# Expert rows scattered in expert order and read back by transposing DMAs, with the shared hidden product computed ahead of the experts' one

## The edit

The shared hidden product comes first, the gates and the routing run beside it, and the experts' hidden product second. Each hidden row is scattered to its two slots in DRAM as soon as it exists, by GpSimd. The list of row numbers is gone, and with it the gathers, the turns on TensorE and the copies out of PSUM: SyncE fetches each tile of 128 slots by one transposing DMA into one of four buffers, two in flight. Both DRAM tensors are filled with zeros earlier (17 MB and 7.6 MB), because slots that no row fills are read too. Three shared output tiles are put between the experts' hidden product and the first expert tile; seven stay behind the loop. Results are stored by SyncE from four buffers, and only as many as there are tiles, rounded up to pairs. Weights of the later experts are loaded by GpSimd's queue. The diff, cut to its core (left out: the hidden products' loops, which trade places, and declarations):

```diff
-U_EIN, U_SIN, U_EXP = 4, 8, 12
-U_SOUT = U_EXP + 2 * EXP
-UNITS = U_SOUT + 2
+U_SIN, U_EIN, U_SOUT, U_EXP = 4, 8, 12, 14
+UNITS = U_EXP + 2 * EXP
+SLOT = [0, 1, 2, 3, 4, 5, 6, 7, 0, 1, 2, 3, 4, 5] + [(6, 7, 0, 1, 2, 3)[k % 6] for k in range(2 * EXP)]
+SP_UNITS = U_EXP + 4
 
 TOPK = 2
 ST = 128
 
 NT = (TOPK * NODES - EXP) // ST + EXP + 1
-NG = NT + 1
 PACK = NT
+NBUF = 4
+COVER = 3
...
-        hg = [mscr[:, 2048 + 1024 * z:3072 + 1024 * z].bitcast(F16) for z in range(2)]
-        ysc = big[:, 0:2048].bitcast(F32)
-        hrow = [big[0:P, 2048 * (z + 1):2048 * (z + 2)] for z in range(2)]
+        hrow = [mscr[0:P, 2048 + 1024 * z:3072 + 1024 * z].bitcast(F16) for z in range(2)]
         xflat = xT[:, :, :, :].rearrange("p s c n -> p (s c n)")
-        hgT = xflat[:, 0:2 * ROWW].rearrange("p (z s j n) -> p z s j n", z=2, s=2, j=J)
-        yb = xflat[:, 2 * ROWW:2 * ROWW + 2 * DIM].bitcast(F32)
-        yg = [xflat[0:P, 2 * ROWW + 2 * DIM * (k + 1):2 * ROWW + 2 * DIM * (k + 2)].bitcast(F32) for k in range(4)]
+        hgT = mscr[:, 0:NBUF * ROWW // 2].bitcast(F16)
+        yb = xflat[:, 0:2 * NBUF * DIM].bitcast(F32).rearrange("p (z d) -> p z d", z=NBUF)
+        yg = [xflat[0:P, 2 * DIM * (NBUF + k):2 * DIM * (NBUF + k + 1)].bitcast(F32) for k in range(4)]
...
-        h_rows = nc.dram_tensor("h_rows", (NODES, ROWW), F16).ap()
+        h_rows = nc.dram_tensor("h_rows", ((NT + 5) * ST, ROWW), F16).ap()
         y_rows = nc.dram_tensor("y_rows", ((NT + 1) * ST, DIM), F32).ap()
-        tok_of = nc.dram_tensor("tok_of", (NG * ST, 1), I32).ap()
...
+            def fetch(i, z):
+                sp.dma_start_transpose(hgT[:, bass.ds((i % NBUF) * ROWW, ROWW)].rearrange("p (j n) -> p j n", n=ST),
+                                       h_rows[bass.ds(i * ST, ST), :]).then_inc(t_in[z], 16)
+
+            def landed(z, n):
+                sp.wait_ge(t_in[z], 16 * n)
+                sp.nop().then_inc(S["t_rdy"], 1)
+
+            def store(i, z):
+                sp.dma_start(y_rows[bass.ds(i * ST, ST), :].unsqueeze(1), yb[:, bass.ds(i % NBUF, 1), :]).then_inc(y_st[z], 16)
+
+            sp.nop().then_inc(S["y_free"], NBUF)
+            sp.wait_ge(S["etab_rdy"], 1)
+            total = borders(sp)[EXP - 1]
+            pairs = sp.snap((total + 3) // 2)
+            sp.wait_ge(S["h_in"], 1)
+            fetch(0, 0)
+            fetch(1, 1)
+            for i in range(4):
+                landed(i % 2, i // 2 + 1)
+                if i >= 2:
+                    sp.wait_ge(S["me_mm"], i - 1)
+                fetch(i + 2, i % 2)
+                if i >= 2:
+                    sp.wait_ge(S["y_cp"], i - 1 + 2)
+                    store(i - 2, i % 2)
+            with sp.Fori(2, pairs) as p:
+                for z in range(2):
+                    landed(z, p + 1)
+                    sp.wait_ge(S["me_mm"], p * 2 + (z - 1))
+                    fetch(p * 2 + (z + 2), z)
+                    sp.wait_ge(S["y_cp"], p * 2 + (z + 1))
+                    sp.wait_ge(y_st[z], 16 * (p - 1))
+                    sp.nop().then_inc(S["y_free"], 1)
+                    store(p * 2 + (z - 2), z)
+            for z in range(2):
+                sp.wait_ge(y_st[z], 16 * ((total + 1) // 2))
+            sp.nop().then_inc(S["y_all"], 1)
+            for z in range(2):
+                sp.wait_ge(t_in[z], 16 * (pairs + 1))
             for t in range(TILES):
-                sp.wait_ge(S["so_add"], t + 1)
+                sp.wait_ge(S["row_done"], t + 1)
...
-                g.dma_start(h_rows[t * P:(t + 1) * P, :], hrow[t % 2]).then_inc(hr_st[t % 2], 16)
-
-
-            pool.wait_ge(S["slots_rdy"], 2)
-            pool.wait_ge(S["tok_zero"], 2)
-            pool.wait_ge(S["y_st"], 16)
-
-            def gather(i):
-                g.indirect_dma_start(hg[i % 2], None, h_rows, bass.IndirectOffsetOnAxis(ap=tokidx[:, i:i + 1], axis=0)
-                                     ).then_inc(g_in[i % 2], 16)
-
-            def gathered(i):
-                pool.wait_ge(g_in[i % 2], 16 * (i // 2 + 1))
-                pool.nop().then_inc(S["g_rdy"], 1)
-
-
-            n = 0
-            for t0, nt in GROUPS:
-                c0, w = t0 * P, nt * P
-                for j in range(J):
-                    pool.wait_ge(S["h_h"], n + 1)
-                    g.tensor_tensor(hT[:, 1, j, c0:c0 + w], mscr[:, 1024 + 512 * (n % 2):1024 + 512 * (n % 2) + w],
-                                    hT[:, 0, j, c0:c0 + w], ALU.subtract).then_inc(S["h_rdy"], 1)
-                    for m in (2 * n, 2 * n + 1) if n < TILES else ():
-                        k, t = m % TOPK, m // TOPK
-                        g.indirect_dma_start(tok_of, bass.IndirectOffsetOnAxis(ap=sloti[:, 1, k, t:t + 1], axis=0),
-                                             tokid[:, t:t + 1], None).then_inc(S["tok_put"], 16)
-                    if n == TILES + 1:
-                        pool.wait_ge(S["tok_put"], 16 * TOPK * TILES)
-                        g.dma_start(tokidx[:, :], tok_of.rearrange("(p i) o -> p (i o)", p=128)).then_inc(S["tok_ld"], 16)
-                    if n == TILES + 2:
-                        pool.wait_ge(S["tok_ld"], 16)
-                        for z in range(2):
-                            pool.wait_ge(hr_st[z], 16 * (TILES // 2))
-                        gather(0)
-                        gather(1)
-                    n += 1
-            gathered(0)
-            for i in range(1, NG):
-                if i + 1 < NG:
-                    pool.wait_ge(S["turned"], i)
-                    gather(i + 1)
-                gathered(i)
-            pool.nop().then_inc(S["g_rdy"], 1)
-
-            pool.wait_ge(S["y_st"], 16 * (NT + 2))
+                for k in range(TOPK):
+                    g.indirect_dma_start(h_rows, bass.IndirectOffsetOnAxis(ap=sloti[:, k, t:t + 1], axis=0), hrow[t % 2],
+                                         None).then_inc(hr_st[t % 2], 16)
+            for z in range(2):
+                pool.wait_ge(hr_st[z], 16 * TOPK * (TILES // 2))
+            pool.nop().then_inc(S["h_in"], 1)
+            for u in range(SP_UNITS, UNITS):
+                pool.wait_ge(S["w_rdy"], u - NSTG + 1)
+                g.dma_start(stg[:, u % NSTG, :], a["units"][u]).then_inc(late_in[u % NSTG], 16)
+
+            pool.wait_ge(S["y_all"], 1)
...
+            act.wait_ge(S["z_rdy"], 1)
+            act.dma_start(h_rows.rearrange("(p t) (q d) -> p (t q) d", p=ST, d=DIM),
+                          zrow[:, :].unsqueeze(1).to_broadcast([ST, (NT + 5) * (ROWW // DIM), DIM])).then_inc(S["h_zero"], 16)
+
+            act.dma_start(y_rows.rearrange("(p t) (q d) -> p (t q) d", p=ST, q=2),
+                          zrow[:, :].bitcast(F32).unsqueeze(1).to_broadcast([ST, 2 * (NT + 1), DIM // 2])).then_inc(S["h_zero"], 16)
...
-            def high(i):
-                act.wait_ge(S["turned"], i + 1)
-                s.activation(hgT[:, bass.ds(i % 2, 1), 0].rearrange("p z j n -> p (z j) n"), turned[0], ACT.Copy).then_inc(S["hg_h"], 1)
+                if t in EIN_LATER:
+                    unit(U_SOUT + EIN_LATER.index(t))
+                if t == 0:
+                    act.wait_ge(S["etab_rdy"], 1)
+                    ends = borders(act)
+                    total = ends[EXP - 1]
+
 
             def result(i):
-                act.wait_ge(S["me_mm"], i)
-                act.wait_ge(S["y_st"], 16 * i)
-                s.activation(yb.unsqueeze(1), PS[:, bass.ds((i + 1) % 2, 1), :], ACT.Copy).then_inc(S["y_cp"], 1)
-                act.wait_ge(S["y_cp"], i)
-                act.dma_start(y_rows[bass.ds((i - 1) * ST, ST), :], yb).then_inc(S["y_st"], 16)
-
-            act.wait_ge(S["turned"], 1)
-            s.activation(hgT[:, 0, 0], turned[0], ACT.Copy).then_inc(S["hg_h"], 1)
-            act.wait_ge(S["turned"], 2)
-            s.activation(hgT[:, 1, 0], turned[0], ACT.Copy).then_inc(S["hg_h"], 1)
-            unit(U_EXP + 4)
-            unit(U_EXP + 5)
+                act.wait_ge(S["me_mm"], i + 1)
+                act.wait_ge(S["y_free"], i + 1)
+                s.activation(yb[:, bass.ds(i % NBUF, 1), :], PS[:, bass.ds(i % 2, 1), :], ACT.Copy).then_inc(S["y_cp"], 1)
+
+            act.nop().then_inc(S["y_cp"], 2)
+            for u in range(U_EXP + 2, U_EXP + 6):
+                unit(u)
             for e in range(EXP):
-                with act.Fori(1 if e == 0 else ends[e - 1], ends[e]) as i:
+                with act.Fori(0 if e == 0 else ends[e - 1], ends[e]) as i:
                     result(i)
-                    high(i + 1)
                 for u in late_units(e):
                     unit(u)
-            result(total)
-
-            with act.Fori(total, NT + 1) as i:
-                act.dma_start(y_rows[bass.ds(i * ST, ST), :], yb).then_inc(S["y_st"], 16)
...
+                dve.wait_ge(S["h_zero"], 32)
...
-            dve.wait_ge(S["turned"], 1)
-            v.tensor_copy(hgT[:, 0, 1], turned[1]).then_inc(S["hg_l"], 1)
-            dve.wait_ge(S["turned"], 2)
 ```

(212 more changed lines are left out.)

197 lines of the change are left out of this document (69 added, 128 removed).

## The computation

```python
flat = layernorm(layernorm(x))                       # (1250, 512), scale and bias in the second
h_shared = swiglu(flat @ shared_in_w.T)              # (1250, 1024)
out_shared = h_shared @ shared_out_w.T + shared_out_b
# gates: one group of two, then the top 2 of its 4 experts, weights topv
h_expert = swiglu(flat @ expert_in_w.T)              # one product for all experts
routed = cnt @ expert_out_bias
for e in range(8):
    routed += comb[:, e:e+1] * (h_expert @ expert_out_weight[e].T)
x = x + out_shared + routed
```

## Where the time went without the edit

| | us |
|---|---|
| median of 3 runs | 725.55 (723.16 to 731.2) |
| span of the profiled execution | 723.8 |
| TensorE products busy | 702.0 (97%) |
| VectorE busy | 386.8 (53%) |
| ScalarE busy | 262.1 (36%) |
| GpSimd busy | 172.3 (24%) |
| granted TensorE clock | 0.9 or more in every slice |
| DMA | 73.90 MB, mean 102 GB/s |

### Its profile

The page is one execution under the profiler, slowest core; times in us unless marked ns, Lnnn a source line. Parts: engine busy times, 40 slices in busy tenths (PEclk is TensorE's granted clock), DMA queues, the critical chain, the costliest instruction groups (busy, mean ns, idle before and its releaser), DMA issues.

```text
span 723.8 us, 12090 instructions
## 1 busy us (share of the span) xinstructions
PE 702.0 (97%) x4382; PEld 434.3 (60%) x4382; DVE 386.8 (53%) x735; ACT 262.1 (36%) x386; POOL 172.3 (24%) x170
## 2 busy tenths in 40 slices
PE   6979999999999999999999999999899999999998
PEld 6646677775676556665766544447655555555554
DVE  5886678966577577865345512222336532531164
ACT  3853233325732322365344223333435352622000
POOL 4250000000070000023223257732222112212462
PEclk9999999999999999999999999999999999999999
DMA  9200003000121330012234212231176847744674
GB/s 247 107 1 1 1 2 117 2 8 8 63 84 60 110 123 1 0 30 58 88 115 125 84 23 59 60 118 59 59 247 212 314 170 246 247 131 140 204 210 150
DMA packets 24416, 73.90 MB, mean 102 GB/s; under 512 B 7058, under 2 KB 7404, under 8 KB 20273
## 3 DMA queue, kind: packets, MB, share of 16 engines
q1 hardware_dynamic: 8607, 39.74, 16.2%
q0 software_dynamic: 10768, 25.52, 12.1%
q10 hardware_dynamic: 4994, 8.01, 3.0%
HBM read 57.90 MB, written 15.31 MB: 101 GB/s over the span
## 4 chain that ended last, share of the span: by engine, by line
PE 86%; DVE 7%; ACT 3%; issue 2%; DMA 1%; POOL 0%; SPq 0%; DVEq 0%; POOLq 0%
PE banks L1356 66%; PE banks L1405 7%; PE banks L1716 4%; PE banks L1393 3%; PE banks L1587 1%; PE banks L1379 1%; DVE st L771 1%; DMA x<-in_x 1%; PE banks L1596 1%; PE banks L1420 1%; ACT big L616 1%; PE banks L1386 1%; PE banks L1559 1%; DVE x L1137 1%; PE banks L1761 0%
## 5 line engine op out<-in xcount | busy, mean ns | idle before, releaser
L1356 PE MATMUL banks<-W,xT 128*125 128x512 f16 (+1 forms) x1392 | 315.1, 381 | 4.4 <-ACT big L472 2.0
L1356 PEld LDWEIGHTS banks<-W,xT 128*125 128x125 f16 (+2 forms) x1392 | 165.4, 121 | 128.0 <-issue 8.0
L1356 PE MATMUL banks<-xT,W 128*128 128x500 f16 (+1 forms) x720 | 128.1, 339 | 0.4 <-DVE xn L1163 0.4
L1356 PEld LDWEIGHTS banks<-xT,W 128*128 128x128 f16 x720 | 69.9, 97 | 56.5 <-issue 0.7
L748 DVE SCALAR_TENSOR_TENSOR W<-stg,W 128x2048 f16<-128x2048 f32 x30 | 68.5, 2304 | 47.6 <-ACT W L438 47.6
L1356 PE MATMUL banks<-W,big 128*125 128x512 f16 x360 | 81.5, 381 | 0.0
L1356 PEld LDWEIGHTS banks<-W,big 128*125 128x125 f16 x360 | 48.4, 137 | 29.2 <-issue 2.3
L369 POOL TENSOR_TENSOR big<-xn,big 125x512 f16<-125x512 f32 x20 | 23.5, 1173 | 170.4 <-ACT big L631 170.4
L380 POOL DMA_INDIRECT xn<-h_rows,tokidx x29 | 34.1, 1175 | 124.5 <-PE banks L1716 108.6
L1326 DVE CAST xT<-banks 128x1024 f32 x22 | 26.9, 1223 | 61.0 <-PE banks L1716 61.0
L438 ACT ACTIVATE W<-stg 128x2048 f16<-128x2048 f32 x30 | 56.3, 1902 | 0.0
(11 more groups left out here) (324 smaller groups left out, 786.9 us busy)
## 6 DMA issues: line engine op xcount, KB each, us to landing
stg<-in_units SPq DMA_DIRECT2D x30, 1024.0 KB, 5.2
y_rows<-xT ACTq DMA_DIRECT2D x29, 256.0 KB, 5.5
h_rows<-big POOLq DMA_DIRECT2D x10, 500.0 KB, 3.6
out_x<-x SPq DMA_DIRECT2D x10, 224.0 KB
stg<-in_wqkT SPq DMA_DIRECT2D x2, 1024.0 KB, 11.1
x<-in_x SPq DMA_DIRECT2D x2, 896.0 KB
xn<-h_rows,tokidx POOLq DMA_INDIRECT x29, 5.6
x<-in_x SPq DMA_DIRECT2D x1, 448.0 KB
```

The source lines that it names most:

```text
L1356: ins = te.matmul(dst, lhs(sl, c), rhs(sr, c), start=(first and c == 0 and k == 0), stop=(last and c == n - 1 and k == 2))
```

## On the chip

The kernel now needs 5.2% more time.

The changed kernel takes 773.88 us (median of 6 runs, 763.3 to 786.67), the kernel before 725.46 us (median of 6). The ratio is 1.052, with a 95% interval of 1.048 to 1.057.

A forecast was written before the change was run, and what follows sets the result against it. TensorE was taken to bound the kernel through loop and tail, and the gathers the changed tail: 663.5 - 27 + 17 = 653.5, then + 15 + 35 = 703.5, with 1.8 us more 705 us; 8 in 10 between 690 and 738.

The forecast's parts named there:

- The zero fills of 24 MB: Zero fills of both DRAM tensors, in a stretch with DMA engines nearly idle: claimed to be free.
- 27 us come off TensorE: All 24 turns leave TensorE: 22 in the loop, 19.6 us, and two inside the 7.5 us gap before it.
- The transposes keep a pace of 5.2 us a tile: Expert loop: transposing DMAs keep 5.2 us per 512 KB beside weight loads and stores; break-even near 6.1 us per tile.
- three cover tiles hide the first: Before the expert loop: three shared output tiles, 17 us, cover the gap until the first transposes land.
- The strongest rival: Expert loop: a transposing DMA sustains one tile in 8 us, loop 184 us, time about 765 us; slower by over 1%: 0.17.
- The tail is bound by the gathers: After the last expert product: 15 us to the first weighted add, then 35 us for ten tiles; 703.5 instead of 694.
- The sum: Whole kernel: 653.5 + 15 + 35 = 703.5, with 1.8 us between span and measured time, 705 us.

The follow-up runs named there:

- light weights: The changed kernel with fills issued by SyncE, transposing fetches, and the last 12 weight loads cut to 1/16 of their bytes: 712.45 us, ratio 0.978.

## Looking back

### Why the prediction was wrong

The forecast was 705 us, and the kernel took 773.9 us. The main cause of the measured outcome is the pair of zero fills on ScalarE's queue: added to the kernel before and nothing else, they took it from 725.7 to 762.8 us, a ratio of 1.051, and the whole change has 1.052. With the fills issued by SyncE, the changed kernel has a ratio of 0.990 instead. The medians divide the 69 us between forecast and measurement: with plain fetches (the same bytes, without the turn) and the fills on SyncE the kernel took 715.5 us, 10.5 us more than forecast; putting the fills back on ScalarE made it 752.3 us, 36.8 us more; and transposing instead of plain fetches made it 773.9 us, 21.6 us more.

**"The zero fills of 24 MB go into a stretch in which the DMA engines are nearly idle, and should be free": this step failed.** The engines were idle, and the bytes are free: with SyncE as the issuer they flowed at 369 GB/s past a TensorE that was busy throughout (120 to 160 us). What had not been asked is who stands at the queue. While the first fill of 17.3 MB drained, the issue of the second held ScalarE for 42.3 us. ScalarE is the engine that empties PSUM for keys and values at that point, so TensorE waited 36 us, and lost 2.6 us more to the lower clock level (a granted clock of 0.50 right after the wait, 12 products in 5.38 us instead of 2.8). The Trainium skill, "DMA: Bandwidth & Descriptors", section "Issuing engines are not separate DMA queues", says that the time to initiate a DMA "is usually small relative to the DMA itself". The first fill agrees, 0.63 us of 48.2; the second does not, 42.3 us of the 67.2 to its landing.

**27 us come off TensorE: right.** With the transposes undisturbed (fills by SyncE, late weights cut to 1/16) the 23 expert tiles ran in 121.85 us without a gap, where the kernel before took 144.2 us from the first expert product to the last. From the end of the hidden products to the end of the loop, without the three cover tiles, it is 126.1 us instead of 151.7: 25.6 us saved, with a wait of 4.3 us still in it.

**The transposes keep a pace of 5.2 us a tile, and three cover tiles hide the first: failed, as the second cause.** The prediction had no price for a transpose and leaned on plain gathers, 5.6 us to land with full weight loads beside them. A transposing fetch takes about 2.5 us of all 16 DMA engines, a plain one 1.7 us (2.3 and 1.5 with only stores beside them), and it is cut into some 2,000 packets instead of 128. With only stores beside it, it landed in 4.5 us. Beside the weight loads one landed in 28.4 us, while the engines were booked full. In the profiled execution, one of the longer ones (784 us), TensorE lost 9.9 us ahead of the loop and 26 us in it (145.6 instead of 119 us), 22.1 us of this in waits for fetched tiles. The cover of 17 us began when the last hidden row was still being made: about 5 us of copies and issuing, 10.1 us of scatter and 11.3 us of transposing stand behind the last hidden product. Even with the transposing down to 5.7 us, with light weights, the cover was 4.3 us short. Plain fetches in the changed kernel gave 12 us back between the shortest runs and 22 us between the medians; and the scatter of the times, 763 to 787 us, shrank to 752 to 755 us. With the fills on SyncE, plain fetches gave only 4 us between the shortest runs, and 21 us between the medians. So the size of this loss differs from one execution to the next, and the runs bound it only roughly. The Trainium skill, "Advanced Engine Details and Errata", section "X-Bar Transpose (TRN2)", has transposing DMAs as fast as regular ones. That doesn't hold here: with only stores beside them a transposing fetch of 512 KB landed in 4.4 us and a plain one in 3.5, for an estimated 2.3 and 1.5 us of engine time, and beside the weight loads the slowest took 31.3 us and 8.7 us.

**The strongest rival (one tile in 8 us, 765 us) met the time of the shorter runs, 763 to 767 us, by luck: it had only a part of the cause.** With light weights a tile every 5.3 us was no trouble, and even in the profiled long run the loop took 6.3 us a tile and not 8. With the fills taken off ScalarE the kernel was 1.0% faster by the ratio, where light weights had 2.2%: the transposes took about half of the gain in the shorter runs and all of it in the longer ones (up to 760.7 us), and the fills turned the rest into a loss.

**The tail is bound by the gathers, 15 us and then 35 us: right, with some luck.** It measured 14.6 and 35.6 us in the changed kernel. But the working, "four tiles took 16.7 us, so ten take about 36", doesn't give that number: four in 16.7 us would make 42 us for ten. The trace of the kernel before has five tiles in these 16.7 us, which makes 33.

**The sum was also short by some 7 us.** With both causes gone, the kernel takes 712 us (light weights) or 715 us (plain fetches), not 705. In the former the trace shows where: the loop ends at 656.9 us instead of 653.5 (the hidden products end 2.0 us later than in the kernel before, and behind them 25.6 instead of 27 us come off, for the 4.3 us that the cover lacks), the first weighted add follows after 16.9 us instead of 15, and the last store of 2.7 us behind the last add had been left out of the sum. The saving was really there, 1.7% (plain fetches) to 2.2% (light weights), though neither of these kernels does the whole work, and of this 1.0% was left by the ratio with transposing fetches beside full weight loads.

That the transposes and the weights collide was shown from both sides, by light weights and by plain fetches. The scatter points the same way: the kernels with transposing fetches beside full weight loads spread over 23 us (fills on ScalarE) and 42 us (on SyncE), those with plain fetches or light weights over 3 us each. What decides whether a single run is a short or a long one stays open. Why a transposing packet gets so little through beside the weights' packets, and whether it matters that those loads come from GpSimd's queue, was not tried and stays open.

### What to carry to other kernels

A transfer is free only if the engine that issues it is free too: before a large or finely cut DMA goes onto the queue of a computing engine, look in the trace at how long the issue itself holds that engine (here 42.3 us), above all for the second one in a row, and give such a DMA to an engine that has nothing to do. When a DMA takes over work from TensorE, price it in time of the DMA engines, together with all the loads that run beside it, and not by its landing time alone. And sum a path to the last store.

### What the runs showed of the hardware that was not expected

- Issuing a 7.6 MB fill in 1 KB pieces behind one of 17.3 MB held the issuing engine for 42.3 us on ScalarE's queue and for 48.7 us on SyncE's. The first took 0.6 to 0.7 us.
- The fills ran at 387 GB/s from SBUF to DRAM in the changed kernel, and TensorE was busy throughout from 112 to 120 us beside the second. Issued by SyncE, they ran while the DMA engines moved 369 GB/s from 120 to 160 us, and TensorE was busy for all of these 40 us.
- The issue of a transposing DMA of 512 KB takes 2.2 us (the median of 28 with light weights; a plain one takes 0.35 us), and up to 23.7 us in the stall, when the engines were booked full.
- With transposing fetches beside large loads the times of one and the same kernel spread over 42 us (718 to 761). They spread over 3 us when those loads were small (710.5 to 713.7), and also with plain fetches beside the large loads (714.5 to 717.1).
